# A transformer layer with routed experts on 8 cores: the second stream of expert tiles begins six tiles on, with more buffers and earlier loads around it

**Profile.** How to read it: one execution, slowest core, us unless ns; L and a number is a source line. 1 busy time by engine, 2 the same in 40 slices (tenths; PEclk the granted TensorE clock), 3 DMA queues, 4 the chain that set the end, 5 groups by cost and what they waited for, 6 DMA issues and landing times.

```text
span 1653.5 us, 22884 instructions; the slowest of 8 cores (1634.5 to 1653.5 us)
## 1 busy us (share of the span) xinstructions
PE 1507.7 (91%) x7667; PEld 694.0 (42%) x7667; DVE 716.7 (43%) x1291; ACT 362.4 (22%) x541; POOL 414.4 (25%) x378
## 2 busy tenths in 40 slices
PE   4999999878998999989959999995999997999994
PEld 2444444334443444434424444442444443444441
DVE  4998777444554545466722222221222221222221
ACT  4887333032222222211001111110111110111110
POOL 1000000000000000001013555543555543555542
PEclk9999999889999999999979999997999998999997
DMA  9999999797699786999465887799987899977784
GB/s 205 221 211 154 169 111 109 111 264 157 211 202 259 179 220 197 168 178 228 181 222 89 132 128 123 135 274 144 166 128 126 121 268 223 141 131 128 110 190 96
DMA packets 247426, 281.50 MB, mean 170 GB/s; under 512 B 180751, under 2 KB 181135, under 8 KB 244624
## 3 DMA queue, kind: packets, MB, share of 16 engines
q0 software_dynamic: 72352, 146.94, 52.0%
q1 hardware_dynamic: 170352, 124.70, 32.9%
q10 hardware_dynamic: 4608, 8.39, 1.4%
HBM read 612.03 MB, written 115.87 MB: 440 GB/s over the span
## 4 chain that ended last, share of the span: by engine, by line
PE 70%; DMA 15%; DVE 8%; issue 5%; ACT 1%; DVEq 0%; POOL 0%; SPq 0%; ACTq 0%; POOLq 0%
PE PH L673 13%; PE PC L673 13%; PE PA L493 7%; PE PY L689 6%; PE PY L614 5%; DMA xT<-xT 5%; PE PC L493 5%; PE PH L595 4%; PE PH L604 4%; DMA x_cache<-xc 4%; PE ptb L689 3%; PE rt L689 3%; DMA out<-xo,ent_sb 3%; DVE wbuf L765 2%; PE PA L563 2%
## 5 line engine op out<-in xcount | busy, mean ns | idle before, releaser
L406 POOL DMA_INDIRECT w<-we_cache,widx x172 | 172.0, 1000 | 318.2 <-PE PY L689 76.9
L673 PE MATMUL PH<-w,xT 128*128 128x512 bf16 x824 | 199.7, 386 | 55.0 <-DMA xT<-xT 54.2
L1193 ACT ACTIVATE h1s<-PH 128x512 f32<-128x512 f32 x119 | 71.0, 596 | 761.7 <-PE PH L673 605.1
L493 PE MATMUL PA<-w,xT 128*128 128x512 bf16 x1024 | 233.4, 381 | 2.2 <-DVE w L777 2.2
L1030 DVE TENSOR_TENSOR xT<-h1s,PH 128x512 bf16<-128x512 f32 x69 | 47.5, 688 | 368.1 <-PE PH L673 368.1
L673 PE MATMUL PC<-w,xT 128*128 128x512 bf16 x824 | 196.6, 382 | 0.0
L493 PEld LDWEIGHTS PA<-w,xT 128*128 128x128 bf16 x1024 | 98.0, 98 | 118.3 <-issue 7.7
L673 PEld LDWEIGHTS PH<-w,xT 128*128 128x128 bf16 x824 | 81.3, 99 | 156.0 <-issue 61.9
L430 POOL DMA_INDIRECT out<-xo,ent_sb x69 | 110.4, 1601 | 96.2 <-DMA out<-xo,ent_sb 76.1
L689 PE MATMUL PY<-w,xT 128*128 128x512 bf16 x560 | 128.5, 383 | 6.5 <-DMA w<-we_cache,widx 6.5
L673 PEld LDWEIGHTS PC<-w,xT 128*128 128x128 bf16 x824 | 81.3, 99 | 99.6 <-issue 4.3
(11 more groups left out here) (141 smaller groups left out, 1596.2 us busy)
## 6 DMA issues: line engine op xcount, KB each, us to landing
xc<-x SPq DMA_DIRECT2D x64, 512.0 KB, 9.2
x_cache<-xc SPq DMA_DIRECT2D x32, 512.0 KB, 11.1
xo<-x_cache SPq DMA_DIRECT2D x32, 512.0 KB, 7.6
out<-xo SPq DMA_DIRECT2D x32, 512.0 KB, 5.8
we_cache<-ew1t POOLq DMA_DIRECT2D x6, 2048.0 KB, 36.7
we_cache<-ew3t POOLq DMA_DIRECT2D x6, 2048.0 KB, 40.0
we_cache<-ew2t POOLq DMA_DIRECT2D x6, 2048.0 KB, 43.1
ln_cache<-xc ACTq DMA_DIRECT2D x32, 256.0 KB, 9.4
```

The costliest lines, as they stand in the source:

```text
L406: g.indirect_dma_start(out=wb[3 * a + m][:, :], out_offset=None, in_=we_hbm[m][:, :], in_offset=IOA(ap=widx[:, j:j+1], axis=0), bounds_che ...
L493: ins = t.matmul(dst[:, h*512:(h+1)*512], xT_v[:, c, i*128:(i+1)*128], wv[w][:, c, h*512:(h+1)*512], start=(c == 0), stop=(c == KC - 1))
L673: ins = t.matmul(banks[half], xgT[n % 4][:, c, :], wv[3 * a + m][:, c, half*512:(half+1)*512], start=(c == 0), stop=(c == KC - 1))
L1193: s.activation(out=h1s[u % 2][:], in_=H1[b], func=AF.Silu).then_inc(s_silu, 1)
```

**Timings so far.**

| | before |
|---|---|
| median of 3 runs | 1661.4 us (1656.5 to 1853.3) |
| profiled execution, its time | 1655.1 us |
| its span, slowest core (core 0) | 1653.5 us (cores 1634.5 to 1653.5) |
| PE busy | 1507.7 us, 91% |
| VectorE / ScalarE / GpSimd busy | 43% / 22% / 25% |
| share of the chain that ended last: PE / DMA / VectorE | 70% / 15% / 8% |
| moved by the core's DMA engines | 281.5 MB, mean 170 GB/s |

**Reference program.**

```python
x = x + attn(layernorm(x))     # q, k, v projections; softmax over features, two sums over tokens
x = x + ffn(layernorm(x))
def ffn(x):                    # xt: all tokens
    probs = sigmoid(xt @ gate_w.T + gate_b)
    w, idx = top_k(probs, 2);  w = w / (sum(w) + 1e-08)      # 2 of 6 experts for each token
    for e in range(6):
        h = silu(xt @ ew1[e].T) * (xt @ ew3[e].T)
        y = y + ge[:, e:e + 1] * (h @ ew2[e].T)              # ge: w where e was chosen, else 0
    z = silu(xt @ fc1.T) * (xt @ fc2.T) @ fc3.T              # shared expert
    return y + z
```

**Modification.** The second stream runs over tiles 41 to 68 and then 35 to 40. The two streams still alternate. Rows are gathered 7 tiles ahead (3 before) into 8 buffers (4), turned 4 tiles ahead (2) into 6 buffers (4), and the output of a tile is made 3 tiles after its hidden units (2); hidden rows and their turned form have 6 buffers (4). The list work of VectorE, and the list sums of TensorE, begin about one block earlier and end at hidden unit 4 of the last block, not at unit 7; the first four row transposes are issued ahead of the last four stores of the shared expert. The x1 tiles lie in four buffers in the weight buffer that the attention left free (two before), x tiles in five (three), loaded four places ahead (two). Cut; the lines left out rename buffers and semaphore counts to match.

```diff
+ROT = 6
+STREAMS = [list(range(NRB + ROT, NR)) + list(range(NRB, NRB + ROT)), list(range(NRB))]
...
 def tile_order():
-    order = [0]
-    b, a = 1, NRB
-    while b < NRB or a < NR:
-        if a < NR:
-            order.append(a)
-            a += 1
-        if b < NRB:
-            order.append(b)
-            b += 1
+    order = []
+    for k in range(NRB):
+        order += [st[k] for st in (STREAMS[1], STREAMS[0]) if k < len(st)]
     return order
...
-    PART_U = {(NSUB - 2, j): j for j in range(8)}
-    PART_U.update({(NSUB - 1, j): 10 + j for j in range(6)})
-    PART_Y = {(NSUB - 2, 1): 8, (NSUB - 2, 7): 9}
-    SUM_U = {(NSUB - 2, 3): 0, (NSUB - 2, 5): 1, (NSUB - 2, 7): 2,
-             (NSUB - 1, 1): 4, (NSUB - 1, 3): 5, (NSUB - 1, 5): 6, (NSUB - 1, 7): 7}
-    SUM_Y = {(NSUB - 2, 1): 3}
+    N_L = NSUB - 2
+    PART_U = {(N_L - 1, 7): 0, (N_L + 1, 0): 13, (N_L + 1, 1): 14, (N_L + 1, 2): 15}
+    PART_U.update({(N_L, j): 3 + j for j in range(8)})
+    PART_Y = {(N_L - 1, 3): 1, (N_L - 1, 7): 2, (N_L, 3): 11, (N_L, 7): 12}
+    SUM_U = {(N_L, 2): 1, (N_L, 4): 2, (N_L, 6): 3, (N_L + 1, 2): 6, (N_L + 1, 3): 7}
+    SUM_Y = {(N_L - 1, 6): 0, (N_L, 0): 4, (N_L, 6): 5}
+    G_AHEAD, T_AHEAD, LAG = 7, 4, 3
...
-        x1t = [xc[:, (3+i)*DM:(4+i)*DM] for i in range(2)]
-        x5 = x1t + xb
+        x5 = [xc[:, (3+i)*DM:(4+i)*DM] for i in range(2)] + xb
+        x1t = [wb[3][:, i*2*DM:(i+1)*2*DM].bitcast(F32) for i in range(4)]
...
-                        if i + 2 < NT:
-                            load_x(i + 2)
+                        if i + 4 < NT:
+                            load_x(i + 4)
...
                     for k in range(4):
                         at_place(place(n, k))
+                    if n == NSUB - 1:
+                        for m in range(T_AHEAD):
+                            turn_rows(m)
                     xo_store(n, 0)
...
-                turn_rows(0)
-                turn_rows(1)
                 for n in range(NR):
-                    if n + 2 < NR:
-                        turn_rows(n + 2)
+                    if n + T_AHEAD < NR:
+                        turn_rows(n + T_AHEAD)
                     turn_hidden(n)
...
-                for n in range(4):
+                for n in range(G_AHEAD + 1):
                     rows(n)
...
                 for n in range(NR):
                     routed_h(n)
-                    if n >= 2:
-                        routed_y(n - 2)
-                routed_y(NR - 2)
-                routed_y(NR - 1)
+                    if n >= LAG:
+                        routed_y(n - LAG)
+                for n in range(NR - LAG, NR):
+                    routed_y(n)
...
-                        if n == NSUB - 1 and j == 7:
+                        if n == N_L + 1 and j == 4:
                             list_entries()
```

More of the change, by code:

```diff
@@ L82, in step_in_stream @@
     def step_in_stream(j):
-        return j if j < NRB else j - NRB
+        return STREAMS[stream(j)].index(j)
     def wsrc(w):
@@ L196, in build_program @@
                 for g in range(8)]
[L199 to L202, removed]
+        xg = [xT_v[:, i, 0:DM] for i in range(8)]
+        xgT = [xT_v[:, i, DM:2*DM].rearrange("p (c t) -> p c t", c=KC) for i in range(6)]
+        hr = [xT_v[:, i, 2*DM:3*DM] for i in range(6)]
+        hT = [xT_v[:, i, 3*DM:4*DM].rearrange("p (c t) -> p c t", c=KC) for i in range(6)]
         lists = rt[:, 0:NV*NR].rearrange("p (k j) -> p k j", k=NV)
@@ L227, in build_program @@
         s_xa = [sem(f"s_xa{i}") for i in range(5)]
-        s_x = [sem(f"s_xin{i}") for i in range(3)]
+        s_x = [sem(f"s_xin{i}") for i in range(5)]
         s_wqf = [sem(f"s_wqf{i}") for i in range(5)]
-        s_x1st = [sem(f"s_x1st{i}") for i in range(2)]
+        s_x1st = [sem(f"s_x1st{i}") for i in range(4)]
         s_ln2st = [sem(f"s_ln2st{i}") for i in range(2)]
@@ L233, in build_program @@
         s_fc = [sem(f"s_fc{i}") for i in range(3)]
-        s_sel, t_list, s_ent = sem("s_sel"), sem("t_list"), sem("s_ent")
+        s_sel = sem("s_sel")
+        t_list, s_ent = sem("t_list"), sem("s_ent")
         s_we = [[sem(f"s_we{a}{j}") for j in range(3)] for a in range(2)]
-        s_xg = [sem(f"s_xg{i}") for i in range(4)]
+        s_xg = [sem(f"s_xg{i}") for i in range(8)]
         s_yst = sem("s_yst")
-        s_xgT = [sem(f"s_xgT{i}") for i in range(4)]
-        s_hT = [sem(f"s_hT{i}") for i in range(4)]
+        s_xgT = [sem(f"s_xgT{i}") for i in range(6)]
+        s_hT = [sem(f"s_hT{i}") for i in range(6)]
         s_xo = [sem(f"s_xo{i}") for i in range(4)]
@@ L268, in load_x @@
                 def load_x(i):
-                    y.dma_start(out=xb[i % 3], in_=x_in[i*128:(i+1)*128, :]
-                                ).then_inc(s_x[i % 3], 16)
+                    y.dma_start(out=x5[(i + 3) % 5], in_=x_in[i*128:(i+1)*128, :]
+                                ).then_inc(s_x[i % 5], 16)
                 load_xa(0)
@@ L292, in _ @@
                                 ).then_inc(s_wqf[c % 5], 16)
-                for i in range(3):
-                    y.wait_ge(s_wc, (8, 4, 5)[i])
+                for i in range(5):
+                    y.wait_ge(s_wc, 4 + i)
                     load_x(i)
@@ L300, in at_place @@
                         y.wait_ge(s_x1, i)
-                        y.dma_start(out=x1_hbm[(i-1)*128:i*128, :], in_=x1t[(i - 1) % 2]
-                                    ).then_inc(s_x1st[(i - 1) % 2], 16)
-                        if i + 2 < NT:
-                            load_x(i + 2)
+                        y.dma_start(out=x1_hbm[(i-1)*128:i*128, :], in_=x1t[(i - 1) % 4]
+                                    ).then_inc(s_x1st[(i - 1) % 4], 16)
+                        if i + 4 < NT:
+                            load_x(i + 4)
                 def xo_store(n, tt):
@@ L310, in xo_store, with turn_rows, turn_hidden @@
                                 ).then_inc(s_xost[tt], 16)
+                def turn_rows(n):
+                    y.wait_ge(s_xg[n % 8], 16 * (n // 8 + 1))
+                    if n >= 6:
+                        y.wait_ge(t_h3, U_R0 + 2 * (n - 5))
+                    y.dma_start_transpose(out=xgT[n % 6], in_=xg[n % 8]
+                                          ).then_inc(s_xgT[n % 6], 16)
+                def turn_hidden(n):
+                    y.wait_ge(s_hb, U_R0 + 2 * (n + 1))
+                    if n >= 6:
+                        y.wait_ge(t_y, Y_R0 + 2 * (n - 5))
+                    y.dma_start_transpose(out=hT[n % 6], in_=hr[n % 6]
+                                          ).then_inc(s_hT[n % 6], 16)
                 for i in range(NPRO):
@@ L321, in _ @@
                             y.wait_ge(t_gk, NT)
-                        y.wait_ge(s_x1st[ti % 2], 16 * (ti // 2 + 1))
+                        y.wait_ge(s_x1st[ti % 4], 16 * (ti // 4 + 1))
                         y.dma_start(out=xo[tt][:], in_=x1_hbm[ti*128:(ti+1)*128, :]
@@ L412, in rows @@
                 def rows(n):
-                    if n >= 4:
-                        g.wait_ge(s_xgT[n % 4], 16 * (n // 4))
+                    if n >= 8:
+                        g.wait_ge(s_xgT[(n - 8) % 6], 16 * ((n - 8) // 6 + 1))
                     j = ORD[n]
                     g.indirect_dma_start(
-                        out=xg[n % 4], out_offset=None, in_=ln2_hbm[:, :],
+                        out=xg[n % 8], out_offset=None, in_=ln2_hbm[:, :],
                         in_offset=IOA(ap=ent[:, j:j+1], axis=0),
                         bounds_check=t_bound, oob_is_err=False
-                        ).then_inc(s_xg[n % 4], 16)
+                        ).then_inc(s_xg[n % 8], 16)
                 def add_rows(n):
@@ L439, in _ @@
                     weights(0, m)
+                for p in range(4):
+                    g.wait_ge(s_x1st[p], 16 * (NT // 4))
                 for p in range(2):
-                    g.wait_ge(s_x1st[p], 16 * (NT // 2))
                     g.wait_ge(s_ln2st[p], 16 * (NT // 2))
                 g.wait_ge(s_ent, 1)
-                for n in range(4):
+                for n in range(G_AHEAD + 1):
                     rows(n)
                 g.wait_ge(t_h1, U_R0)
-                weights(NRB, 0)
+                weights(ORD[1], 0)
                 g.wait_ge(t_h3, U_R0)
-                weights(NRB, 1)
+                weights(ORD[1], 1)
                 g.wait_ge(t_y, Y_R0)
-                weights(NRB, 2)
+                weights(ORD[1], 2)
                 def nxt(n):
-                    j = ORD[n] + 1
-                    return None if j in (NRB, NR) else j
+                    st = STREAMS[stream(ORD[n])]
+                    k = step_in_stream(ORD[n]) + 1
+                    return st[k] if k < len(st) else None
                 for n in range(NR):
-                    if n > 0 and n + 3 < NR:
-                        rows(n + 3)
+                    if n > 0 and n + G_AHEAD < NR:
+                        rows(n + G_AHEAD)
                     if nxt(n) is not None:
```

(55 more changed lines are left out.)

**Predicted.** The prediction took TensorE to bound the kernel; 17 us (seam) + 32 us (two holes) + 4 us (x1 buffers) = 53 us, from 1661 to 1608 us, range 1588 to 1640 us.

**Effect.** The edit saved 2.7% of the run time.

| | before | after |
|---|---|---|
| median of 10 runs each | 1661.7 us | 1626.6 us |
| ratio of the undisturbed runs | 1 | 0.9729 (95%: 0.9681 to 0.9777), 45 us less |
| profiled execution: spans of the 8 cores | 1634.5 to 1653.5 us | 1584.8 to 1619.1 us |
| mean of these 8 spans | 1641.2 us | 1597.8 us |
| PE busy on the slowest core | 1507.7 us, 91% | 1501.9 us, 93% |

A forecast was written before the change was run, and what follows sets the result against it.

The forecast's parts named there:

- the longer leads: Routed stage: gathers and transposes get more lead, counted with the shifted tile order towards closing both stalls but for 5 us.
- the x1 buffers: Shared blocks: they take away some of the chain's 19.64 us store wait, where TensorE idles little; worth 4 us.
- two holes: Routed stage at 1100 and 1350 us, both streams changing expert: losses of 22 and 15 us close but for 5, gaining 32.
- The seam: After the shared expert: a stretch losing 22.5 us, transposes queued behind the last output stores; 17 us to be gained.
- the seam keeps perhaps 5 us: After the shared expert: with transposes no longer behind the stores, perhaps 5 us remain for the second stream's first weights.
- The new hole of 40 us at the seam: After the shared expert: crowded loads stall 40 us, single expert changes 15 us each; ends near 1700 us; slower: 0.03.
- The tail of output adds stays: End of the kernel: the output adds after the routed work stay as before, so no time is gained or lost.
- The added load of an expert's weights: Routed stage: one more expert change, 6 MB of weights, should hide and cost no time.

**Why the prediction was right, and where its terms were off.**

**The main cause is the rotation, as the prediction had it.** The kernel before with the rotation alone took 1626.4 us, 0.978 of its time (36 us less; 95% interval 27 to 46), and the whole change takes 0.973 (45 us less); the changed kernel without the rotation took 1652.6 us, 0.996. Before, both streams changed expert within three tiles of each other, twice, and about 12 MB of weights were asked for at once; TensorE ran 130 and 165 matmuls in two stretches of 50 us in which 234 fit. Take the rotation out of the changed kernel, and the stretches hold 129 and 166. With the streams six tiles apart the weights come one expert at a time, and both stretches are full but for a wait of 5.6 us on two cores. The prediction expected 32 us from this; the measured 36 us, the longer tail below already taken off, are of that size.

How much of the 45 us is the rotation's own is less sure. With the rotation and the longer leads both taken out of the change, so that the earlier lists, transposes and the x1 buffers were left, the kernel took 1623.6 us, in a single execution, 38 us less than before, though its two holes were there (30 us of waits as a mean over the cores). The parts ahead of the routed stage may thus bring about as much alone as the rotation alone, and the two together less than their sum.

The Trainium skill, "DMA: Bandwidth & Descriptors", section "Queues, rings and completion order", says that each DMA engine takes turns between its queues packet by packet. The traces agree in kind: in the holes weights and transposes were under way together, and a lead for the rows only changed which arrived last. Queues of core 0 before in 20 us of the first hole, then in 20 quiet us (packets, MB, share); q0 carries weights and rows, q1 the transposes:

```profile
q0 software_dynamic: 570, 6.12, 95.9%
q1 hardware_dynamic: 526, 0.13, 7.7%
...
q0 software_dynamic: 1251, 1.36, 44.5%
q1 hardware_dynamic: 4224, 1.05, 36.4%
```

With the rotation alone, one expert's weights crowd the transposes as well (5.70 MB and 1087 packets from 1100 to 1120 us on core 0), but TensorE has no wait there; that it takes two changes on end to use up the turned rows in store is argued from this. By how many packets each queue was held up, no run here shows.

**The longer leads, which the prediction counted as a help to close the holes, did nothing measurable.** With the leads of before and all else changed the kernel took 1608.7 us (0.970). Without the rotation the longer leads left the holes at the same size on average, ended mostly by a weight instead of a turned row, and the kernel took 1652.6 us with them and 1623.6 us without them (one execution), so there they may even cost time. A longer lead for the rows did not bring the weights of two experts any sooner.

**The seam, where the routed stage follows the shared expert, was to give 17 us; the slowest core got almost none of it.** The reason given was right: the first transposes waited behind the last output stores, and with them put behind the stores again TensorE waited 18.6 to 21.8 us there on every core. But the slowest core's time did not move beyond the noise (1617.8 against 1619.0 us), though the mean of the cores did, by 9 us. Without that hole TensorE meets the second stream's first weights: on core 3 it waited 13.7 us for one of them. And two cores of eight (4 and 5) lost 9 us ahead of the last block's outputs, waiting for VectorE's last product of hidden units. Cores 4 and 5 wait the same way, 9 us each, in the changed kernel without the rotation; core 5 is the slowest core in five of the changed kernel's eight executions, and the slowest core is the metric. The step that missed is "the seam keeps perhaps 5 us": 3 us on the best core, 24 us on the worst, 10 us as a mean against 23 us before. The new hole of 40 us at the seam, named as the way to slower, did not come.

**The x1 buffers, the tiles of the first residual sum, were put at 4 us and are worth 10 to 15.** With two x1 buffers and three x buffers put back, the kernel took 1633.7 us, 0.987 of before, and the mean of the cores rose by 15 us. The prediction counted only the idle time of the shared expert's blocks. About half of the gain lies ahead of them: the mean start of the shared expert's first matmul over the cores moved from 364.4 to 357.8 us, and TensorE's busy time from 340 to 560 us rose by 12 us, from 196 us to 208 us on core 0. Within the blocks TensorE waited 33 us with the two buffers put back, 24 us in the changed kernel and 28 us before (345 to 820 us, means over the cores); by these starts and waits the way from before to after holds some 10 us of it.

The start of the first routed matmul, as a mean over the eight cores, shows that these two parts, the transposes and the buffers, make up all of the earlier start: 867 us before and 838 us after, 29 us; with two x1 buffers it is 13 us later than after, with the transposes behind the stores 16 us later.

**"The tail of output adds stays" was wrong by 6 to 10 us, by core.** From TensorE's last matmul to the end of the span core 0 took 15 us before and 23 us after; core 3 took 16 and 23, and 22 with the rotation alone. So the rotation brings it, not the lag of the output. The last output adds in the chain of core 0, first before, then after (start, us, what):

```profile
1624.68 7.66 DMA out<-xo,ent_sb
1633.13 5.96 DMA out<-xo,ent_sb
1639.85 2.73 DMA out<-xo,ent_sb
```

```profile
1552.35 6.84 DMA out<-xo,ent_sb
1559.99 7.79 DMA out<-xo,ent_sb
1568.58 5.94 DMA out<-xo,ent_sb
1575.27 6.11 DMA out<-xo,ent_sb
```

Each add waits for the one before it. Before, one of the last adds took 2.73 us; after, all take about 6 us or more. What the queue of core 0 moved between 1639.8 and 1643 us before, around the short add, was (packets, MB, share):

```profile
q0 software_dynamic: 144, 0.00, 2.2%
```

So that add was of an empty tile, by its place in the order tile 68, the last number. The rotation moves it away from the end of the second stream and puts full tiles, 35 to 40, there.

**The sum.** Predicted 53 us less (1608 us), measured 45 us less by the ratio. The holes were sized about right, the x1 buffers gave 6 to 11 us more than thought, the seam almost nothing on the slowest core, and the tail took 6 to 10 us back. The total is near because misses of either sign cancel, and that part is luck. The added load of an expert's weights (287.8 against 281.5 MB moved) hid, as expected: behind 1450 us, where it falls by the order, TensorE waits 7 us as a mean over the cores against 5 us before. The terms do not add up exactly: the rotation alone leaves 9 us for the rest (0.9782 less 0.9729, of 1661.7), with intervals of 8 to 9 us on either side of both, while the mean of the cores, which no single stall decides, fell by 17 us from the rotation alone (1616.4 us) to the whole change (1599.6 us), of which some 4 us can be the chip. The slowest core hides part of what the other parts won; how much, the runs do not settle.

**What to carry to other kernels.**

When two streams take turns and each reloads its buffers at data-dependent but predictable points, look at where these points fall together, and shift one stream against the other; here a change of order alone was worth 2.2% (1.6 to 2.8%), and longer leads nothing that could be measured. Judge a gain on one core's trace against all cores: the fix of the seam won 9 us on the mean and nothing measurable on the slowest. An order that ends with the emptiest tiles had the shorter serial tail here, by 6 to 10 us.

**What the runs showed of the hardware that was not expected.**

- The output add of a tile that moved 0.00 MB (144 packets) still took 2.73 us from issue to landing, and the next one waited for it.
- Core 5 lost 9.1 us in the middle of a group of eight matmuls, where the profile shows no wait for a semaphore. TensorE's timeline (start, us, line, what, idle before):

```profile
853.76 0.59 PE L683 MATMUL PC<-w,xT 128*128 128x512 bf16 x2
863.46 2.72 PE L683 MATMUL PC<-w,xT 128*128 128x512 bf16 x6 [9.10 <-issue]
```

The queues of that core between 860 and 864 us (packets, MB, share):

```profile
q1 hardware_dynamic: 236, 0.53, 103.9%
q0 software_dynamic: 78, 1.06, 62.9%
q8 instruction: 1, 0.02, 1.7%
```

One packet of code (q8) moved among the crowded data queues, between 860.5 and 861 us, some 2.5 us before TensorE went on, which would fit a late load of instructions; this is argued, not shown, for no run took it away. The Trainium skill, "Runtime: NRT & Kernel Launch", section "Instruction fetch mechanics", says that code is streamed in blocks of 16 KiB by DMA and that crossing a block boundary is mostly hidden; the 0.02 MB of the packet agree with the size, and the 9.1 us, if they are this, with the exception. The 9 us at VectorE's last product on cores 4 and 5 are not explained; no packet of code moved there.
